# A graph layer's gather: 35 edge blocks for a tile of 128 nodes, counted from both ends, in place of 18 for each half tile

### What is the reference?

```
xw       = einsum('nd,rdh->nrh', x, W_rel)              # 6250 nodes, 16 relations, 256 wide
messages = xw[src, edge_type]                           # 206250 edges, sorted by dst
agg      = segment_sum(messages, dst, num_segments=6250)
out      = relu(agg + x @ W_self + bias)
x = x + out + mix(xn)                                   # xn = layernorm(x); an attention-like mix
x = x + ffn(layernorm(x))                               # shared MLP and 4 gated experts
```

### Which lines change?

GN becomes 128, so a tile is one group, and its 35 blocks come from two reads of 18 x 128 edges: 18 blocks forward from the tile's first edge (FWD), and 17 (BWD) that end with its last edge. The two reads overlap by 35 x 128 less the tile's edges; in the forward read the keys of the overlap are raised by 2^20, so that they match no column. The number of reads stays 98. Windows are counted from both ends and not cut at node 64. RB becomes 5, MSLOT 11, PSLOT 23. The general path's own lists are laid out anew.

```diff
-GN = 64
+GN = 128
-BLOCKS = 18
+FWD, BWD = 18, 17
+BLOCKS = FWD + BWD
+HALF = FWD * P
+MASKED = HALF - 5 * P
-RB = 6
+RB = 5
-PE_AT = ((0, 1, 3, 10, 12, 17), (0, 9, 10, 16, 18, 22), (0, 9, 10, 16, 18, 22))
+PE_AT = ((0, 1, 3, 10, 12, 17), (0, 9, 10, 16, 18, 21), (0, 9, 10, 16, 18, 21))
...
+def reach(b):
+    lo = floor(P * b / DEG - Z * sqrt((DEG - 1) * P * b / DEG) / DEG)
+    hi = ceil(P * (b + 1) / DEG + Z * sqrt((DEG - 1) * P * (b + 1) / DEG) / DEG) + 1
+    return max(lo, 0), min(hi, GN)
...
+    out = [reach(b) for b in range(FWD)]
+    for b in range(BWD):
+        lo, hi = reach(BWD - 1 - b)
+        out.append((GN - hi, GN - lo))
...
+QUARTERS = GN // BANK_N
+FIRST = [bs[0] for bs in IN_QUARTER]
+LAST = [bs[-1] for bs in IN_QUARTER]
...
                 for b in range(TB):
-                    if b == BLOCKS:
+                    if b == FWD:
...
             for k in range(5):
                 act.wait_ge(s["turned"], k + 1)
-                act.activation(idx_t[:, 0:NG, b0:b0 + nb].rearrange("p g b -> p b g"),
-                               banks[k][:, 0:nb * P].rearrange("p (b c) -> p b c", c=P)[:, :, 0:NG], ACT.Copy)\
-                    .then_inc(s["turned_s"], 1)
+                for o, (b0, nb) in turned_part(k):
+                    last = act.activation(idx_t[:, 0:NG, o * FWD + b0:o * FWD + b0 + nb].rearrange("p g b -> p b g"),
+                                          banks[k][:, 0:nb * P].rearrange("p (b c) -> p b c", c=P)
+                                          [:, :, o * T:(o + 1) * T], ACT.Copy)
+                last.then_inc(s["turned_s"], 1)
...
+            link(dve.tensor_tensor(half_c[0:T, 5:7], banks[7][0:T, 0:2], ec[0:T, 4:6], ALU.subtract))
...
+            link(dve.scalar_tensor_tensor(key_g, rel, float(R), typ_g, ALU.mult, ALU.add))
+            dve.tensor_tensor(key_g[:, MASKED:HALF], key_g[:, MASKED:HALF], places[hv, :], ALU.add)\
+                .then_inc(s["edges_kf"], 1)
...
-                if bb == 0 and (b or not isinstance(t, int) or t):
-                    pe.wait_ge(s["lo_done"], (n_before - 1) * H)
-                if bb == FIRST1 and (b >= BLOCKS or not isinstance(t, int) or t):
-                    pe.wait_ge(s["lo_done"], n_before * H)
+                if b in FIRST:
+                    q = FIRST.index(b)
+                    if q >= 2 or not isinstance(t, int) or t:
+                        pe.wait_ge(s["lo_done"], (QUARTERS * t + q - 1) * H)
```

More of the change, by code:

```diff
@@ L35 @@
 PADDST = 8191
+PAD_EDGES = ceil((NP - N) * DEG)
 SCALE = 64.0
@@ L89 @@
 WMAX = max(hi - lo for lo, hi in WIN) * R
-LAST0 = max(b for b, (lo, hi) in enumerate(WIN) if lo < BANK_N)
-FIRST1 = min(b for b, (lo, hi) in enumerate(WIN) if hi > BANK_N)
+QUARTERS = GN // BANK_N
+IN_QUARTER = [[b for b, (lo, hi) in enumerate(WIN) if lo < (q + 1) * BANK_N and hi > q * BANK_N]
+              for q in range(QUARTERS)]
+FIRST = [bs[0] for bs in IN_QUARTER]
+LAST = [bs[-1] for bs in IN_QUARTER]
+assert FIRST[2] > LAST[0] + 1 and FIRST[3] > LAST[1] + 1 and FIRST[0] == 0 and LAST[3] == TB - 1
 def build(nc, x, src, dst, etype, w_rel, w_self, g_bias, w_qkv, b_qkv, w_out, b_out, s_w1, s_b1,
@@ L189, in build @@
         wr_f = wr[:, :, :, :, :].rearrange("p a b c d -> p (a b c d)").bitcast(F32)
-        src_g, dst_g, typ_g = (wr_f[0:NG, j * CAP:(j + 1) * CAP].bitcast(I32) for j in range(3))
-        key_g, srcf_g = (wr_f[0:NG, j * CAP:(j + 1) * CAP] for j in (3, 4))
+        src_g, dst_g, typ_g = (wr_f[0:HALVES, j * HALF:(j + 1) * HALF].bitcast(I32) for j in range(3))
+        key_g, srcf_g = (wr_f[0:HALVES, j * HALF:(j + 1) * HALF] for j in (3, 4))
+        places = wr_f[:, 5 * HALF:5 * HALF + HALF - MASKED]
         wstage = (work[:, 12:12 + RH, :], work[:, 12 + RH:12 + 2 * RH, :])
@@ L244, in chunk_rows, with turned_part @@
             return slice(c * CH * P, (c + 1) * CH * P)
+        def turned_part(k):
+            return [(o, (4 * k, min(4, n - 4 * k))) for o, n in enumerate((FWD, BWD))]
         NC_P = T // CH
@@ L672, in g_and_m @@
                         w16_act(W16_ACT_AT.index(b))
-                    if b % MSLOT in M_AT and ms[b // MSLOT] is not None:
+                    if b < MS * MSLOT and b % MSLOT in M_AT and ms[b // MSLOT] is not None:
                         m_act(ms[b // MSLOT], M_AT[b % MSLOT])
-                    if b % BLOCKS == LAST0:
-                        hi_part(t, b // BLOCKS, 0)
-                    if b % BLOCKS == BLOCKS - 1:
-                        hi_part(t, b // BLOCKS, 1)
+                    if b in LAST:
+                        hi_part(t, LAST.index(b))
             g_and_m(0, (None, None, 0), weights=True)
@@ L777, in ln_dve @@
                 ins.then_inc(s["xn_ready"], 1)
-            first_node = group_c[0:NG, 2 * BLOCKS:2 * BLOCKS + 1]
+            hv = slice(0, HALVES)
+            first_col = group_c[hv, 2 * BLOCKS:2 * BLOCKS + 1]
+            is_bwd, anchor, base_node, shift, span = (half_c[hv, j:j + 1] for j in range(5))
             dve.wait_ge(s["rows_in"], 16)
-            dve.tensor_copy(rfb[:, :], rows[:, 0:1].to_broadcast([ROWS, NG])).then_inc(s["rf_ready"], 1)
+            dve.tensor_copy(rfb[:, :], rows[:, 0:1].to_broadcast([ROWS, HALVES])).then_inc(s["rf_ready"], 1)
             ln_dve(0, 0)
```

200 lines of the change are left out of this document (112 added, 88 removed).

### What does the profiler show before the change?

One profiled execution on the slowest core, in us unless ns is written; L12 is line 12 of the kernel. 1 busy time (PEld: TensorE's weight loads), 2 busy tenths in 40 slices (PEclk: granted clock), 3 DMA queues, 4 the chain that ended last, 5 costly groups with the idle time before them and its releaser, 6 DMA issues.

```text
span 2403.1 us, 51193 instructions
## 1 busy us (share of the span) xinstructions
PE 1973.3 (82%) x17028; PEld 1598.2 (67%) x17028; DVE 1258.6 (52%) x4513; ACT 682.2 (28%) x1708; POOL 1747.4 (73%) x1836
## 2 busy tenths in 40 slices
PE   0268878878878888989998988998998988998997
PEld 0246656556656667777777777786786777777775
DVE  5755645554564555454454455465465454454452
ACT  1322222221221222233233233233232232232232
POOL 2477777777777777777777777777777777777771
PEclk9679999999999999899999999899999998998997
DMA  8654444444444444444444444444444444444441
GB/s 250 200 147 139 144 129 135 144 132 128 143 140 130 139 139 124 133 128 120 134 124 119 133 126 121 124 135 120 123 136 118 125 134 120 123 135 119 124 133 23
DMA packets 171597, 317.80 MB, mean 132 GB/s; under 512 B 38444, under 2 KB 113967, under 8 KB 171147
## 3 DMA queue, kind: packets, MB, share of 16 engines
q0 software_dynamic: 85184, 234.68, 34.8%
q1 hardware_dynamic: 84664, 81.19, 10.7%
q10 hardware_dynamic: 1638, 0.84, 0.1%
HBM read 284.60 MB, written 34.46 MB: 133 GB/s over the span
## 4 chain that ended last, share of the span: by engine, by line
PE 39%; POOL 30%; issue 12%; DMA 8%; DVE 8%; ACT 2%; DVEq 0%; POOLq 0%; ACTq 0%; SPq 0%
POOL ring L495 30%; PE bank L1290 11%; PE bank L1271 8%; DMA ring<-table,idx_now 5%; PE bank L1293 5%; PE bank L1285 3%; PE bank L1313 2%; DVE hot L913 2%; PE bank L1407 1%; DVE s_lo L932 1%; PE bank L1432 1%; PE bank L1421 1%; DMA work<-L_gnn_W_rel 1%; DMA wr<-typ_p,ei 1%; PE bank L1402 1%
## 5 line engine op out<-in xcount | busy, mean ns | idle before, releaser
L495 POOL DMA_INDIRECT ring<-table,idx_now x1764 | 1704.8, 966 | 531.2 <-issue 498.0
L1271 PE MATMUL bank<-hot,ring 128*128 128x192 f16 (+9 forms) x8232 | 757.7, 246 | 255.8 <-DMA ring<-table,idx_now 211.8
L1271 PEld LDWEIGHTS bank<-hot,ring 128*128 128x128 f16 x8232 | 632.2, 101 | 357.7 <-issue 153.8
L913 DVE TENSOR_SCALAR hot<-iota,key_now,hot_v 128x128 f16<-128x128 f16 (+5 forms) x1772 | 513.0, 347 | 39.0 <-PE bank L1271 17.5
L1290 PE MATMUL bank<-wr,s_hi 128*128 128x256 f16 x3136 | 371.6, 278 | 0.0
L1290 PEld LDWEIGHTS bank<-wr,s_hi 128*128 128x128 f16 x3136 | 314.3, 100 | 58.1 <-issue 9.6
L932 DVE SCALAR_TENSOR_TENSOR s_lo<-s_hi,bank 128x512 f16<-128x512 f16 x392 | 250.2, 678 | 33.7 <-ACT s_hi L629 33.4
L629 ACT ACTIVATE s_hi<-bank 128x512 f16<-128x512 f32 x392 | 211.6, 592 | 181.9 <-PE bank L1271 181.2
L1293 PE MATMUL bank<-wr,s_lo 128*128 128x256 f16 x1568 | 187.2, 273 | 0.0
L1293 PEld LDWEIGHTS bank<-wr,s_lo 128*128 128x128 f16 x1568 | 153.4, 98 | 17.7
L941 DVE SCALAR_TENSOR_TENSOR u_g<-bank,x_g 128x256 f32<-128x256 f32 x49 | 20.7, 422 | 270.4 <-PE bank L1293 260.7
(11 more groups left out here) (203 smaller groups left out, 2002.9 us busy)
## 6 DMA issues: line engine op xcount, KB each, us to landing
ring<-table,idx_now POOLq DMA_INDIRECT x1764
work<-table SPq DMA_DIRECT2D x49, 128.0 KB
xnt_d<-work SPq DMA_DIRECT2D x49, 128.0 KB
xnt_g<-xnt_d SPq DMA_DIRECT2D x49, 128.0 KB
q2nt_d<-work SPq DMA_DIRECT2D x49, 128.0 KB
work<-q2nt_d SPq DMA_DIRECT2D x49, 128.0 KB
x_g<-x SPq DMA_DIRECT2D x48, 128.0 KB
u_d<-u_g SPq DMA_DIRECT2D x48, 128.0 KB
```

The lines of the kernel that those rows point to most:

```text
L495: pool.indirect_dma_start(ring[:, b, :], None, own, bass.IndirectOffsetOnAxis(ap=idx_now[:, parity, b:b + 1], axis=0), oob_is_err=False)\
L913: dve.tensor_scalar(hot[:, b % OH, 0:w], iota16[:, lo * R:hi * R], key_now[:, b:b + 1], hot_v[:, b % BLOCKS:b % BLOCKS + 1], ALU.is_equal, ...
L1271: last = mm(banks[2 * q + h][:, (l - q * BANK_N) * R:(r - q * BANK_N) * R], ring[:, b, part * D + h * P:part * D + (h + 1) * P], hot[:, b ...
```

### How fast was the old version?

| | |
|---|---|
| median of 3 runs | 2404.38 us (2403.81 to 2405.78) |
| the profiled execution | 2404.67 us, its span 2403.1 us |
| busy share of the span | PE 82%, PEld 67%, DVE 52%, ACT 28%, POOL 73% |
| mean granted TensorE clock | 0.926 of full speed |

### What was predicted before the run?

POOL's issuing of gathers was taken to bound the kernel. From 2404.67 us, gathers -61.6, head +2.7 and tail -3.9 gave 2341.9, stated as 2342, with a range of 2333 to 2368.

### Faster or slower?

The edit saved 2.5% of the run time.

The changed kernel takes 2344.99 us (median of 4 runs, 2342.86 to 2346.18), the kernel before 2405.08 us beside it (4 runs, 2403.81 to 2406.06): ratio 0.9752, 95% interval 0.9741 to 0.9764. The profiled execution took 2342.86 us, 61.8 us less than that of before. From here on times are in us.

A forecast was written before the change was run, and what follows sets the result against it.

The forecast's parts named there:

- What bounds it: Whole run: POOL's issuing of gathers sets the pace; no wait before a gather exceeds 0.3 us, and PE has a reserve.
- One gather a tile, -61.6 us: POOL's gathers: 49 fewer at 1.258 us each save 61.6 us.
- Matmuls on PE, hidden: PE in each tile: 24 more matmuls add 1.04 us, at most 2.2, costing no time if PE's reserve covers it.
- the 0.7 us that I worked out: PE in the ffn tiles: reserve shrinks from 3.0 to 0.7 us, 43.4 needed against POOL's new 44.14.
- the 1 that I named as a sign: Ffn tiles: PE's wait for rows falls from 3.0 to about 1 us a tile.
- Bank places, 0: Two places where banks return after four blocks: added wait taken as 0, bounds 0 and 1.9 us at each.
- Head, +2.7: Before the first gather: small DVE instructions 1.15, raising keys 0.5, ACT's copies 1.0; sum 2.7 us, bounds 1.0 to 5.0.
- Tail, -3.9: After the last gather: l2 inside the wait for rows and fewer columns save about 3.9 us, bounds 0 and 4.5.
- PE as the bound: Rival in the ffn tiles: PE needs 45.0 us against 44.14, +26 us, 2368; chance 13%.
- Transfers: Rival in the gathers: transfers, not POOL's issuing, set the pace, saving only 23.2 us, about 2380; chance 2%.
- the bank places: Rival: PE stands the whole 1.91 us at both places in every tile, about 2460; chance 5%.

The follow-up runs named there:

- run 4: Thirty one-column PE matmuls put ahead of the ffn tiles, in the changed kernel (2340.54 us) and in one not regathering block 34 after tile 0 (2281.78 us).
- Run 7: Changed kernel plus thirty one-column PE matmuls, with DVE's adds summing k2n and k4 left out (2331.36 us), doubled (2365.90 us) or fed from PSUM (2333.42 us).
- e1: Kernel before, with step l2 of the third ffn slot one block earlier, ahead of the last batch of rows: 2402.93 us, ratio 0.9997.
- e8: Changed kernel, with DVE writing a second, unread one-hot of 160 columns behind each one-hot from the second tile on: 2420.6 us, ratio 1.0074.
- run 5: Changed kernel with twelve more 512-column matmuls a tile on PE (2436.11 us), and the same with eighty one-column matmuls ahead of the ffn tiles (2347.21 us).
- e11: Changed kernel with twelve more 512-column PE matmuls a tile, and eighty one-column matmuls ahead of the ffn tiles: 2347.21 us, ratio 0.9771.
- e9: Changed kernel plus thirty one-column PE matmuls ahead of the ffn tiles, less DVE's two adds summing k2n and k4: 2331.36 us, ratio 0.9688.
- e5: Changed kernel with thirty one-column matmuls on PE, once, just ahead of the ffn tiles: 2340.54 us, ratio 0.9736.
- run 1: Step l2 of the third ffn slot moved one block: earlier in the kernel before (2402.93 us), later in the changed kernel (2346.28 us).
- e6: Changed kernel with block 34 not gathered again after tile 0 and thirty one-column PE matmuls ahead of the ffn tiles: 2281.78 us, ratio 0.9497.
- e12: Changed kernel plus thirty one-column PE matmuls, with ACT writing k4 and a copy of k2n to PSUM for DVE's adds: 2333.42 us, ratio 0.9708.
- e7: Changed kernel with twelve more 512-column bias matmuls a tile on PE: 2436.11 us, ratio 1.0130.
- e3: Changed kernel with six more 512-column bias matmuls on PE at the head of each tile's relations: 2346.86 us, ratio 0.9759.
- e2: Changed kernel with step l2 of the third ffn slot one block later, inside the last batch again: 2346.28 us, ratio 0.9754.
- e4: Changed kernel with block 34 of each tile not gathered again after tile 0, PE's work the same: 2319.54 us, ratio 0.9645.

### Why the prediction came out right, step by step

- **What bounds it.** Right. POOL's waits for a place stay at 0.3 us over 1715 gathers, and run 4 shows a further gather at its full 1.258 us.
- **One gather a tile, -61.6 us.** The mechanism held and the size was 6.7 us too large: -54.9. I priced a gather at what it takes alone; 6.5 us went into longer gathers. From 155 to 880 us, in the mix tiles, the excess rose from 12.5 to 17.4 us, and 4.6 of these 4.9 lie in gathers beside the two adds (8.2 to 12.9 us). Run 7 shows that the adds lengthen the gathers that they meet; that the rhythm of blocks and slots decides which they meet, and how deep they cut, is a guess of mine. How much of the rise belongs to the change is not settled: that part was 8.9 us in e1, which has the layout of before, and 9.3 to 14.4 in the variants with the adds unchanged on the new layout (e8, with other DVE work around them, 8.2). After 880 us the excess rose by 1.9 us, and that stays open.
- **Matmuls on PE, hidden.** Right, and the reserve was larger than the 0.7 us that I worked out: about 2.6 us (run 5). The added matmuls cost less than the 1.04 us that I called the least: the group of L1327 grew by (793.2 - 757.7) / 49 = 0.72 us a tile, at a granted clock of 0.938 over the whole execution in place of 0.926. And counting nothing for the clock was too cautious: in e11 its granted share is 0.98, against 0.94 before. With half speed at the lower level, 0.12 - 0.04 of the time at 1.2 GHz is worth 0.08 x 0.5 x 44.3 = 1.8 us a tile by estimate, and 0.7 + 1.8 = 2.5. That shorter waits give the clock back, as I argued, is not shown: it is 0.98 in e9 too, where PE waits 95.7 us for rows from 1000 to 2240 us, and 0.95 in the changed kernel with 17.0. In the changed kernel itself most of the reserve was spent on the branch, 4.0 us a pair, which I had not seen coming. That PE's row waits came out at 0.6 us a tile, near the 1 that I named as a sign, is therefore luck: without the long branch they are 2.0 (e5).
- **Bank places, 0.** Right in the sum: from 1000 to 2240 us the waits for `s_lo` are 15.1 us, six waits, 0.5 us a tile, and none reached POOL. The longest, 2.8 us, lies above my bound of 1.9.
- **Head, +2.7.** Measured 1.2, which is within what executions differ by: in the runs on the new layout the first gather starts between 104.18 and 106.83. The edges arrived at 60.04, 0.75 us later, but between 59.14 and 60.75 in the other runs on the new layout. Ten copies on ACT take 3.30 us where five took 3.40, so the 1.0 us that I put there was not paid. The raising of keys took 4.09 us, not 0.7, in place of a check that before took 3.56 at that spot; both were held up by POOL (last section). In e5 the raising was not, and took 0.83 us; that run has the earliest first gather.
- **Tail, -3.9.** Measured -8.1, of which run 1 shows 3 to 9 in profiles and nothing firm in medians. The wait for the last rows fell from 6.26 to 1.97 us, and from the last landing the last block ends at 2306.6, 3.8 us later, against 9.1 us before (2365.9 - 2356.8, by the line below and the earlier trace rows). The rest came behind the last block, 37.2 to 34.6 us. Kernels of the new layout with l2 in the same place, and POOL unhindered, had tails of 44 to 50 us, so part of the 8.1 is chance.

```profile
2365.58 0.31 PE L1271 MATMUL bank<-hot,ring 128*128 128x80 f16 x4
```

- **The rivals.** PE as the bound did not come; run 5 shows how near it was: 2.6 us more a tile on top of the long branch cost 91 us. Transfers do not set the pace (e6), and the bank places cost nothing.

### What carries over to other kernels?

Find the pacing engine by its waits, not its busy share; then a saved instruction is worth its start-to-start distance, less what its neighbours begin to cost. Measure another engine's reserve by giving it idle work: a reserve read from waits misses what a higher granted clock adds, and a run that seems to show a bound may show something else that no busy time counts. Where POOL issues indirect gathers, look at DVE's adds with both inputs in SBUF beside them: fed from PSUM on one side, those of this kernel stopped lengthening gathers. And look at the branch that closes a long loop: its cost can change with code that has nothing to do with it.

### What was not expected of the hardware?

**DVE and POOL hold each other up, in both directions.** Run 7 shows gathers held up by adds with both inputs in SBUF. The kernel before shows the reverse: its check of 98 x 18 numbers, two inputs in SBUF, took 3.56 us, and ended with a POOL instruction that had begun a microsecond earlier. On DVE, and then on POOL:

```profile
63.22 3.56 DVE L813 TENSOR_TENSOR gate<-wr,group_c 98x18 f32<-98x18 f32 x1
66.82 0.18 DVE L815 TENSOR_TENSOR gate<-wr,group_c 98x18 f32<-98x18 f32 x1
```

```profile
62.23 4.52 POOL L452 TENSOR_TENSOR work<-s_lo,work 128x1792 f16<-128x1792 f32 x1 [14.97 <-ACT work L576]
```

The same check right behind it takes 0.18. In the changed kernel the raising of keys stands there and takes 4.09 us; its checks then take 0.17. POOL's instruction there, and then both as they stand in e5, where POOL's had ended before:

```profile
62.81 4.70 POOL L482 TENSOR_TENSOR work<-s_lo,work 128x1792 f16<-128x1792 f32 x1 [14.24 <-ACT work L609]
```

```profile
57.46 3.57 POOL L482 TENSOR_TENSOR work<-s_lo,work 128x1792 f16<-128x1792 f32 x1 [6.04 <-ACT work L609]
...
64.88 0.83 DVE L870 TENSOR_TENSOR wr<-wr 98x640 f32<-98x640 f32 x1
```

In the changed kernel DVE's instruction ends 0.67 us after POOL's (64.09 + 4.09 and 62.81 + 4.70), about what it takes by itself. The Trainium skill, "SBUF — State Buffer", section "SBUF: two separate sides", tells of a pair of ports that the two engines share as an exclusive lock, and has a box on DVE and transfers issued by POOL. The trace agrees for these adds: beside them 16 of 55 gathers are long in e5 with both inputs in SBUF, none of 59 in e12 with one in PSUM. It is not the whole story: of the gathers beside another DVE addition with both inputs in SBUF (L1021, in e12 L1022; 128 x 256 from float16) only 5 of 52 are long in the changed kernel, and 4 of 58 in e12.

**A loop's place in the code.** Thirty matmuls ahead of a loop, without a change in it, take its closing branch from 4.0 to 0.21 us and the fetches from 150 to 24. Length alone does not decide: e7 and e11 run the same loop, longer than the changed kernel's, and the branch takes 4.75 us in one and 0.21 in the other. Why just these places are bad was not settled: e3, e5, e6, e9 to e12 have the short branch, e2, e4, e7 and e8 the long one, but no run moved the loop along in steps.
